# The ninth conv tap of layer 1, padded with zero weight rows from 64 to 128 contraction rows

## The chip, the cores and the metric

The kernel runs on one core of one Trainium2 chip. The metric is device time in microseconds (us). The kernel before takes 31222.33 us (median of 3 runs, 31212.81 to 31237.3). The engines are called as in the profile: PE is TensorE (matmul), PEld its weight load, DVE VectorE, ACT ScalarE, POOL GpSimd, SP SyncE.

## The reference

Eight images of 64 channels and 256x256 pixels go through two layers. Layer 0 is a convolution block with group norm and gates; the change doesn't touch it. Layer 1, the part at hand, cut to what matters:

```python
hidden = einsum('bchw,oc->bohw', group_norm(x), w_hidden)     # 64 -> 304 channels
hdw    = depthwise_conv_3x3(hidden, w_dw)                     # 304 channels
q, k, v, v_value = split(hdw, 4)                              # 76 channels each
qf, kf, vf = rfft2 of the 8x8 patches of q, k, v;  vf *= fft_param
# phases and amplitudes of qf*kf and vf mixed, three irfft2, three layer norms
x = x + einsum('bchw,oc->bohw', concat(v_value * out_j), w_proj)
```

## The kernel before

The 1x1 projection to 304 channels and the depthwise 3x3 are one convolution: for each of nine taps a weight matrix of 64 input channels by 304 outputs, `w_hidden` times that tap's depthwise weight. A matmul contracts over partitions. The 128 partitions hold two image rows' worth of the 64 channels (`ynorm[:, k, a]`: rows shifted by one against each other), so that one matmul does two taps. Three matmuls with the weights `WA` (L604) do six taps; one with `WB[:, 0]` (L605) does two; the ninth tap stands alone: `WB[0:64, 1]` (L606), with 64 partitions. These five matmuls write 128 pixels by 304 outputs into one PSUM bank; call that a block. In float32 the hardware runs each matmul as two passes, so the profile counts ten records in a block. Here `psum<-WB,arena 64*128` means 64 contraction rows, 128 pixels.

A step is one superblock of 8x64 pixels: four blocks. An image has 128 steps, eight images 1024. In a step PE runs, in this order: the six inverse DFT matmuls of three steps earlier (`idft`, L586 and L587), the four blocks (`conv`), twelve transposes (`transpose_cat`, L627), the six DFT matmuls (`dft`, L614, over three PSUM banks, so that the fourth waits until ACT has copied the first out), and the output projection (`project`, L636). All is written out by hand as one loop of eight steps; each engine runs its own list in order and waits on semaphores.

What the other engines do in a step, in the order of their lists, with the lines that matter:

- ACT: copies each conv block out of PSUM (`evacuate`, L765); behind the second block it squares the deviations (L795), behind the third the spectra (L800, L802); after the fourth it copies the transposes (L810), takes the logarithm of the norms (L813), and then copies the six DFT results (L819).
- POOL: three products with v_value (L880, wait on L795), the norms (L887, wait on L802), two sums of their logarithms (L891, L893), and v times its parameter (L897).
- DVE: in three steps of four one third of the next image row's normalisation (L1244; its first third waits for the row's DMA). Then it adds the projection to the output (`residual1`, L1234, waits on PE's `project` of the step before), the `spectra` (first instruction L1173), deviations and layer norm (L1198 to L1223), the guards (L1149, two instructions: the first over four planes, the second over two), the cross products (L1159, L1164, L1165) and the variances (L1205, L1208).
- SP: loads the next row for L1244, but only after the stored row of the residual add (L1234 of every fourth step) is out.

The logarithm L813 waits on POOL's L887, and the fourth DFT matmul waits on the copy L819 behind L813.

Of the kernel before, what the change touches and what calls it, by code (L numbers as in the profile page):

```python
# [48 lines left out]
def build(nc, B, io, out):  # L49
    ctx = ExitStack()  # L50
    with ctx:
        def sb(name, shape):
            return ctx.enter_context(nc.sbuf_tensor(name, shape, F32))

        def sem(name):
            return ctx.enter_context(nc.semaphore(name))
# [38 lines left out]
        WA = sb("WA", [128, 3, E4])  # L95
        WB = sb("WB", [128, 2, E4])
# [32 lines left out]
        def carve(parts, n):  # L129
            a = arena[0:parts, used[0]:used[0] + n]  # L130
            used[0] += n
            return a
# [5 lines left out]
        ynorm = carve(128, 2 * 2 * (W + 2) * P).rearrange("p (k a w r) -> p k a w r", k=2, a=2, r=P)  # L138
# [89 lines left out]
        conv_done = sem("conv_done")  # L228
# [225 lines left out]
        def _(pe):  # L454
            mm = nc.tensor.matmul
# [4 lines left out]
            for q in range(2):  # L460
                for j in range(3):
                    last = mm(psum[64 * q:64 * q + 64, 0, 0:1], pwT[0:64, j, :], dbc[0:64, j:j + 1],
                              start=(j == 0), stop=(j == 2))
# [3 lines left out]
            for k in range(6):  # L467
                mm(psum[:, 2 + k, 0:456], ones_row[:, :], wdrow[:, 456 * k:456 * k + 456],
                   start=True, stop=True).then_inc(p_setup, 1)
# [3 lines left out]
            with pe.Fori(0, B) as b:  # L473
# [68 lines left out]
                for ho in range(2):  # L542
# [3 lines left out]
                    for n in range(14):  # L546
                        a, dy = n // 7, n % 7
                        mm(psum[:, 4, 256 * ho:256 * ho + 256], band7[:, n, 128 - BAND_LO:256 - BAND_LO],
                           maps[:, a, ho, dy:dy + H], start=(n == 0), stop=(n == 13))
                    for n in range(14):  # L550
                        a, dy = n // 7, n % 7
# [37 lines left out]
                def conv(n, t, row):  # L589

                    k = (t // SBROW) % 2
                    if t % SBROW == 0:
                        pe.wait_ge(yp_done, b * PROWS + row + 1)
                    for q in range(BLK):
                        if 4 * t + q >= 2:
                            pe.wait_ge(hdw_done, b * 4 * NSB + 4 * n + (q - 1))
                        c0 = HW * (q // 2) + 32 * (t % SBROW) + 16 * (q % 2)
                        o = psum[:, q % 2, 0:E4]

                        def pixels(half, a, dx):  # L600
                            return ynorm[0:64 * half, k, a, c0 + dx:c0 + dx + 16, :].rearrange("p w r -> p (w r)")

                        for dx in range(3):
                            mm(o, pixels(2, 0, dx), WA[:, dx, :], start=(dx == 0), stop=False)  # L604
                        mm(o, pixels(2, 1, 0), WB[:, 0, :], start=False, stop=False)  # L605
                        mm(o, pixels(1, 1, 2), WB[0:64, 1, :], start=False, stop=True).then_inc(conv_done, 1)  # L606

                def dft(n, t):

# [30 lines left out]
                def layer1(m, s, g):  # L640
                    if 3 <= s < NSB + 3:
                        idft(m - 3, s - 3)
                    if s < NSB:
                        conv(m, s, m // SBROW if isinstance(m, int) else g * 2 + (s % LBODY) // SBROW)
                    if s >= 4:
                        transpose_cat(m - 4, s - 4, m, s)
                    if s < NSB:
                        dft(m, s)
                    if s >= 4:
                        project(m - 4, s - 4, m, s)  # L650
# [253 lines left out]
        def _(dve):  # L904
            v = nc.vector
# [42 lines left out]
            for q, row, other in ((0, 0, 3), (1, 4, 1)):  # L948
                v.tensor_copy(PW5[64 * q:64 * q + 64, 64 * q:64 * q + 64], pwT[64 * q:64 * q + 64, 2, :])
                half = slice(64 * q, 64 * q + 64)  # L950
# [16 lines left out]
            for q in range(2):  # L967
                v.tensor_tensor(WB[64 * q:64 * q + 64, 0, :], whT[64 * q:64 * q + 64],
                                wdb[64 * q:64 * q + 64, 6 + q, :], ALU.mult)
            v.tensor_tensor(WB[0:64, 1, :], whT[0:64], wdb[0:64, 8, :], ALU.mult)  # L970

            for matrix, factor in ((FR, -SCALE), (FI, -SCALE), (GR, SCALE ** -2), (GI, SCALE ** -2)):
                v.tensor_scalar(matrix[:, :], matrix[:, :], factor, None, ALU.mult)
# [368 lines left out]
```

## Time and profile before

| | |
|---|---|
| median of 3 runs | 31222.33 us |
| profiled execution | 31272.32 us, span 31270.7 us |
| PE busy | 27707.1 us, 89% |
| DVE, ACT, POOL busy | 82%, 54%, 39% |
| mean granted TensorE clock | 0.952 |

Busy PE is modelled (matmuls are pipelined), so 89% does not mean that PE is at its peak. In a timeline, the distance from one start to the next says how long a matmul holds PE; the duration of one record is longer, because it overlaps the next. "x6" at the end of a row means that six records in a row are merged. `[0.55 <-ACT arena L819]` at a row's end is the time the engine idled ahead of it and who ended that.

### The profile page before, as it was taken

The page shows a single profiled execution, that of the slowest core. Times are in us where ns is not written, and L with a number is a line of the kernel's source. Part 1 is how long each engine was busy: PE and PEld are TensorE (multiplying, and loading weights), DVE is VectorE, ACT ScalarE, POOL GpSimd, SP SyncE. Part 2 cuts the span into 40 slices and gives each one's busy share as a digit, 9 for nine tenths or more (in the row PEclk, how much of TensorE's full clock was granted, in tenths as well). Part 3 has the DMA queues.
Part 4 walks back from the last instruction along what each step waited for, and adds up shares of the span by engine and source line. Part 5 has one row for each costly group of instructions (what it writes and reads, how often), then busy time and mean ns, then how long its engine had stood idle before and what let it go on. Part 6 is the DMA issues. An engine that isn't in the chain of part 4 may idle for free.

```text
span 31270.7 us, 398411 instructions
## 1 busy us (share of the span) xinstructions
PE 27707.1 (89%) x108858; PEld 16166.8 (52%) x108858; DVE 25719.3 (82%) x38255; ACT 16897.8 (54%) x33368; POOL 12122.9 (39%) x8196
## 2 busy tenths in 40 slices
PE   7799987999879998799987999879998799987999
PEld 3455534555345554455544555445554455544555
DVE  7688876888778887788877888778887788877888
ACT  4455554555555555555554555545555555554555
POOL 1344413444134441344414444144441444414444
PEclk9899988999889998899988999989999899998999
DMA  1211112111121111211112111121111211112111
GB/s 25 67 37 37 34 23 67 36 37 34 25 69 37 35 32 24 69 37 37 31 24 69 37 37 31 24 69 37 37 31 23 70 36 37 33 22 70 37 37 31
DMA packets 1035091, 1236.21 MB, mean 40 GB/s; under 512 B 47658, under 2 KB 966806, under 8 KB 966934
## 3 DMA queue, kind: packets, MB, share of 16 engines
q1 hardware_dynamic: 1033623, 1222.66, 16.8%
q14 instruction: 1282, 10.50, 0.1%
q8 instruction: 186, 3.05, 0.0%
HBM read 951.54 MB, written 270.86 MB: 39 GB/s over the span
## 4 chain that ended last, share of the span: by engine, by line
issue 45%; PE 27%; POOL 18%; ACT 4%; DMA 3%; SPq 1%; DVE 1%; ACTq 1%; POOLq 1%; DVEq 0%
PE psum L604 9%; POOL arena L880 5%; POOL arena L887 5%; PE psum L606 4%; POOL arena L897 3%; PE psum L605 3%; PE psum L614 3%; PE psum L586 2%; DMA x_scratch<-arena 2%; POOL arena L893 2%; PE psum L636 2%; PE psum L587 2%; ACT arena L813 2%; POOL arena L891 2%; POOL arena L848 2%
## 5 line engine op out<-in xcount | busy, mean ns | idle before, releaser
L880 POOL TENSOR_TENSOR arena<-arena 128x304 f32<-128x304 f32 x3072 | 4271.3, 1415 | 9865.8 <-ACT arena L795 9865.8
L604 PE MATMUL psum<-WA,arena 128*128 128x304 f32 x24576 | 7294.8, 433 | 194.6 <-DVE arena L1244 194.6
L765 ACT ACTIVATE arena<-psum 128x304 f32<-128x304 f32 x4096 | 1737.6, 424 | 8637.7 <-PE psum L606 8637.7
L604 PEld LDWEIGHTS psum<-WA,arena 128*128 128x128 f32 x24576 | 4421.3, 190 | 2683.7 <-issue 1469.2
L1058 DVE SCALAR_TENSOR_TENSOR arena<-arena,tap_w 128x512 f32<-128x512 f32 x4096 | 3094.7, 756 | 145.4
L606 PE MATMUL psum<-WB,arena 64*128 64x304 f32 x8192 | 3180.3, 468 | 0.0
L605 PE MATMUL psum<-WB,arena 128*128 128x304 f32 x8192 | 2767.6, 419 | 0.0
L614 PE MATMUL psum<-arena,FI 128*80 128x304 f32 x6144 | 2138.3, 430 | 609.1 <-ACT arena L819 609.1
L848 POOL TENSOR_TENSOR arena<-arena 128x512 f32<-128x512 f32 x512 | 652.5, 1274 | 5122.7 <-ACT arena L703 5122.7
L819 ACT ACTIVATE arena<-psum 80x304 f32<-80x304 f32 x6144 | 2342.0, 415 | 407.9 <-PE psum L614 218.2
L1149 DVE SCALAR_TENSOR_TENSOR arena<-arena 80x1216 f32<-80x1216 f32 (+1 forms) x2048 | 2480.0, 1251 | 41.4 <-ACT arena L776 41.4
L887 POOL TENSOR_TENSOR arena<-arena 80x912 f32<-80x912 f32 x1024 | 2413.6, 2357 | 173.5 <-ACT arena L802 173.3
L1244 DVE TENSOR_SCALAR arena<-arena,cols 64x2048 f32<-64x2048 f32 (+1 forms) x768 | 1728.0, 2252 | 877.2 <-DMA arena<-x_scratch 868.9
L586 PE MATMUL psum<-arena,GR 80*128 80x304 f32 x6144 | 2209.0, 441 | 26.8 <-issue 26.8
L897 POOL TENSOR_TENSOR arena<-arena,param 80x608 f32<-80x608 f32 x1024 | 1831.6, 1789 | 931.1 <-ACT arena L819 930.6
L614 PE MATMUL psum<-arena,FR 128*80 128x304 f32 x6144 | 2115.5, 426 | 18.3 <-ACT arena L765 18.3
L587 PE MATMUL psum<-arena,GI 80*128 80x304 f32 x6144 | 2102.5, 424 | 0.0
L683 ACT ACTIVATE arena<-psum,cols 64x512 f32<-64x512 f32 (+1 forms) x3312 | 2078.3, 650 | 32.2
L606 PEld LDWEIGHTS psum<-WB,arena 64*128 64x128 f32 x8192 | 1206.7, 185 | 1688.5 <-issue 1688.5
L1159 DVE TENSOR_TENSOR arena<-arena 80x1216 f32<-80x1216 f32 x1024 | 2075.2, 2027 | 0.0
L479 PE MATMUL psum<-cols,consts 128*128 128x1 f32 x128 | 37.5, 362 | 2142.1 <-DVE cols L998 2084.8
L1234 DVE TENSOR_TENSOR arena<-arena,psum 128x256 f32<-128x256 f32 x1024 | 430.5, 420 | 1765.3 <-PE psum L636 1748.9
(162 smaller groups left out, 51735.8 us busy)
## 6 DMA issues: line engine op xcount, KB each, us to landing
arena<-x_scratch SPq DMA_DIRECT2D x1024, 512.0 KB, 8.2
arena<-in_x SPq DMA_DIRECT2D x512, 512.0 KB, 6.8
x_scratch<-arena SPq DMA_DIRECT2D x256, 512.0 KB, 6.9
arena<-x_scratch SPq DMA_DIRECT2D x512, 256.0 KB, 4.0
out<-arena SPq DMA_DIRECT2D x512, 256.0 KB, 3.3
arena<-band_scratch SPq DMA_DIRECT2D x8, 1344.0 KB, 6.3
band_scratch<-arena SPq DMA_DIRECT2D x1, 1344.0 KB, 4.8
x_scratch<-padrow SPq DMA_DIRECT2D x16, 64.0 KB, 2.0
```

The source lines that it names most:

```text
L586: mm(o, GR[:, :], z[:, 0, :], start=True, stop=False)
L587: mm(o, GI[:, :], z[:, 1, :], start=False, stop=True).then_inc(idft_done, 1)
L604: mm(o, pixels(2, 0, dx), WA[:, dx, :], start=(dx == 0), stop=False)
L605: mm(o, pixels(2, 1, 0), WB[:, 0, :], start=False, stop=False)
L606: mm(o, pixels(1, 1, 2), WB[0:64, 1, :], start=False, stop=True).then_inc(conv_done, 1)
L614: mm(psum[0:NF2, 2 + k % 3, 0:SBN], (FR, FI)[k % 2][:, :], hdw[:, t % 4, :, (k // 2) * E:(k // 2) * E + E], start=True, stop=True).then_in ...
L819: fn(spec[:, s % 2, c, :], psum[0:NF2, 2 + c % 3, 0:SBN], ACT.Copy).then_inc(ft_done, 1)
L880: last = tt(dev[:, (s - 3) % 2, j], dev[:, (s - 3) % 2, j], hdw[:, (s - 3) % 4, :, 3 * E:E4], ALU.mult)
L887: tt(n2[:, :, :], sv[:, :, 0, :], sv[:, :, 1, :], ALU.add).then_inc(n2_done, 1)
L897: tt(v, v, param[:, :].unsqueeze(1).to_broadcast([NF2, 2 * BLK, E]), ALU.mult).then_inc(vpar_done, 1)
L1058: i = v.scalar_tensor_tensor(o, rows, tap_w[:, k:k + 1], o, ALU.mult, ALU.add)
L1149: v.scalar_tensor_tensor(z, over[:, k0:k1, :].rearrange(flat), THR, z, ALU.subtract, ALU.min).then_inc(done, 1)
```

## The change

`WB[64:128, 1]`, which no matmul read before, is filled with zeros once in the setup, and the ninth tap's matmul takes all 128 partitions of weights and pixels. The upper 64 pixel rows (`ynorm[64:128, k, 1]`) are read by the matmul of L605 already; now they also meet the zero weights. The number and order of the instructions in the loops of all engines stay as they were; DVE has one memset more in the setup.

```diff
-                        def pixels(half, a, dx):
-                            return ynorm[0:64 * half, k, a, c0 + dx:c0 + dx + 16, :].rearrange("p w r -> p (w r)")
+                        def pixels(a, dx):
+                            return ynorm[:, k, a, c0 + dx:c0 + dx + 16, :].rearrange("p w r -> p (w r)")
 
                         for dx in range(3):
-                            mm(o, pixels(2, 0, dx), WA[:, dx, :], start=(dx == 0), stop=False)
-                        mm(o, pixels(2, 1, 0), WB[:, 0, :], start=False, stop=False)
-                        mm(o, pixels(1, 1, 2), WB[0:64, 1, :], start=False, stop=True).then_inc(conv_done, 1)
+                            mm(o, pixels(0, dx), WA[:, dx, :], start=(dx == 0), stop=False)
+
+                        for tap in range(2):
+                            i = mm(o, pixels(1, 2 * tap), WB[:, tap, :], start=False, stop=(tap == 1))
+                        i.then_inc(conv_done, 1)
...
             v.tensor_tensor(WB[0:64, 1, :], whT[0:64], wdb[0:64, 8, :], ALU.mult)
+            v.memset(WB[64:128, 1, :], 0.0)
```

## Rows read from the trace of the kernel before

**Rows 1.** Page, costliest groups: busy us, mean ns | idle before, releaser.

```profile
L606 PE MATMUL psum<-WB,arena 64*128 64x304 f32 x8192 | 3180.3, 468 | 0.0
L606 PEld LDWEIGHTS psum<-WB,arena 64*128 64x128 f32 x8192 | 1206.7, 185 | 1688.5 <-issue 1688.5
```

**Rows 2.** Timeline of PE, two blocks, rest of the step: start us, us, instruction.

```profile
2712.12 1.70 PE L604 MATMUL psum<-WA,arena 128*128 128x304 f32 x6
2713.65 0.68 PE L605 MATMUL psum<-WB,arena 128*128 128x304 f32 x2
2714.26 0.78 PE L606 MATMUL psum<-WB,arena 64*128 64x304 f32 x2
2714.97 1.80 PE L604 MATMUL psum<-WA,arena 128*128 128x304 f32 x6
...
2723.82 1.53 PE L627 MATMUL psum<-consts,arena 128*128 128x128 f32 x12
...
2727.47 0.74 PE L614 MATMUL psum<-arena,FI 128*80 128x304 f32 x2 [0.55 <-ACT arena L819]
...
2733.93 1.70 PE L604 MATMUL psum<-WA,arena 128*128 128x304 f32 x6
```

**Rows 3.** Timeline of POOL, the same step and the next.

```profile
2719.55 4.23 POOL L880 TENSOR_TENSOR arena<-arena 128x304 f32<-128x304 f32 x3 [10.13 <-ACT arena L795]
2723.75 2.36 POOL L887 TENSOR_TENSOR arena<-arena 80x912 f32<-80x912 f32 x1
...
2745.71 2.35 POOL L887 TENSOR_TENSOR arena<-arena 80x912 f32<-80x912 f32 x1
```

**Rows 4.** Timeline of DVE over six steps.

```profile
2709.06 0.42 DVE L1234 TENSOR_TENSOR arena<-arena,psum 128x256 f32<-128x256 f32 x1 [2.83 <-PE psum L636]
...
2717.99 2.12 DVE L1149 SCALAR_TENSOR_TENSOR arena<-arena 80x1216 f32<-80x1216 f32 x2
...
2728.71 2.16 DVE L1244 TENSOR_SCALAR arena<-arena,cols 128x2048 f32<-128x2048 f32 x1 [2.57 <-DMA arena<-x_scratch]
2730.94 0.42 DVE L1234 TENSOR_TENSOR arena<-arena,psum 128x256 f32<-128x256 f32 x1
...
2740.34 2.75 DVE L1149 SCALAR_TENSOR_TENSOR arena<-arena 80x1216 f32<-80x1216 f32 x2
...
2752.82 0.42 DVE L1234 TENSOR_TENSOR arena<-arena,psum 128x256 f32<-128x256 f32 x1 [0.77 <-PE psum L636]
2753.16 1.21 DVE L1173 TENSOR_TENSOR arena<-arena 80x304 f32<-80x304 f32 x1
...
2775.01 0.42 DVE L1234 TENSOR_TENSOR arena<-arena,psum 128x256 f32<-128x256 f32 x1 [2.55 <-PE psum L636]
2775.35 0.47 DVE L1173 TENSOR_TENSOR arena<-arena 80x304 f32<-80x304 f32 x1
...
2783.60 2.12 DVE L1149 SCALAR_TENSOR_TENSOR arena<-arena 80x1216 f32<-80x1216 f32 x2
...
2796.63 0.42 DVE L1234 TENSOR_TENSOR arena<-arena,psum 128x256 f32<-128x256 f32 x1 [4.90 <-PE psum L636]
...
2816.33 2.15 DVE L1244 TENSOR_SCALAR arena<-arena,cols 128x2048 f32<-128x2048 f32 x1 [2.97 <-DMA arena<-x_scratch]
2818.32 0.42 DVE L1234 TENSOR_TENSOR arena<-arena,psum 128x256 f32<-128x256 f32 x1
...
2827.81 2.75 DVE L1149 SCALAR_TENSOR_TENSOR arena<-arena 80x1216 f32<-80x1216 f32 x2
...
2849.61 2.75 DVE L1149 SCALAR_TENSOR_TENSOR arena<-arena 80x1216 f32<-80x1216 f32 x2
```

**Rows 5.** Timeline of PE, first steps of an image.

```profile
1142.49 3.22 PE L604 MATMUL psum<-WA,arena 128*128 128x304 f32 x6 [23.76 <-DVE arena L1244]
...
1191.30 0.74 PE L614 MATMUL psum<-arena,FI 128*80 128x304 f32 x2 [1.64 <-ACT arena L819]
```

**Rows 6.** One stretch of layer 1: busy us of PE, PEld, DVE, ACT, POOL, clock.

```profile
1146.00:2174.00 1028.00, 995.87 (x4079) 593.29 (x4080) 886.38 (x1216) 573.73 (x1206) 486.19 (x324) 1.00 0.15 35
```

## Prediction

> **What bounds the kernel now.** I read the page's costliest groups first, for the matmul that changes, then one stretch of layer 1, then the timelines of PE, POOL and DVE over the same steps. In the stretch PE is busy for 995.87 of 1028 us, DVE for 886.38, at full granted clock [rows 6]. That looks like PE alone, but two things speak against it: PE idles 0.55 us ahead of the fourth DFT matmul in a step that lasts 21.81 us (2712.12 to 2733.93), and ACT's copy releases it [rows 2]. So each step has a wait in which a chain through the other engines ends last, and a faster conv meets that chain.
>
> The chain, with times from the first step shown. DVE adds the residual at R = 2709.06, as soon as PE's projection is done; conv starts at T = R + 3.06 [rows 2, 4]. DVE reaches the guards at G = 2717.99, which is R + 8.93 [rows 4]. POOL's three products L880 start at 2719.55 (T + 7.43), after ACT's squares behind conv's second block; POOL's norms L887 end at N = 2723.75 + 2.36 = 2726.11 = G + 8.12 [rows 3]. The fourth DFT matmul starts 1.36 after N (logarithm, copy), the next conv 6.46 after that [rows 2].
>
> From G to N DVE and POOL take turns. In this step the two guards take 2.12 us; in the next 2.75, with N = 2745.71 + 2.35 = 2748.06, only 7.72 behind G = 2740.34 [rows 3, 4]. I read that as one thing: an instruction of one of them holds the other back. Where POOL's first product gets in ahead of the second guard, the guard waits, but one DVE instruction fewer (L1165) stands ahead of L887. I call these the long order (8.12) and the short order (7.72). The Trainium skill says so too, page "SBUF — State Buffer", section "SBUF: two separate sides": the port pair that VectorE and GpSimd share is an exclusive lock for a whole instruction, taken by whichever starts first. By that rule the sum is the chain below; without it, it would be the 600 us of the second rival.
>
> **The change part by part.** *The memset in the setup:* one DVE instruction in 31 ms, nothing.
>
> *The matmul itself.* Six L604 records take 1.53 us from start to start, 0.255 each; a pair with 128 rows is 0.51. L605 to L606 is 0.61, L606 to the next L604 0.71. A first block lasts 2.85 (2712.12 to 2714.97), the other three (2723.82 - 2714.97) / 3 = 2.95; ten records at 0.255 would be 2.55 [rows 2]. So changing from 128 to 64 rows and back costs 0.30 + 3 x 0.40 = 1.50 us a step. What it costs can be seen in the weight loads: those of L606 have 1688.5 us of idle time ahead of them, 0.2 us each over 8192, ended by no engine [rows 1]; they start only when the matmul ahead is through. With equal shapes I take 0.255 for all ten. Were PE all, 1024 x 1.50 = 1536 us would go.
>
> The Trainium skill has a rule against this, in "TensorE: Matmul & The Clock Gate", Part 3 on row and column tiling: a weight load overlaps matmuls in flight only when its row group differs. By it equal shapes would expose two more loads a block, 2 x 0.185 x 4096 = 1.5 ms slower (estimate). The trace disagrees: L604 to L604 and L604 to L605, with equal rows, stand 0.255 apart though every one has a load.
>
> *What the chain lets through.* The second block ends 0.6 to 0.7 us earlier, so POOL can start at about T + 6.8 instead of T + 7.43. The rest of PE's gain waits at the fourth DFT matmul. Step by step over the eight of a loop pass, from R to R (conv to conv less the same 3.06):
>
> - Step 0, now 21.88 (2709.06 to 2730.94). G is T + 5.87, its first guard ends near T + 7.2; POOL at 6.8 gets in: short order. The next conv would start at T + 5.87 + 7.72 + 1.36 + 6.46 = T + 21.41. But the next R needs the row load: L1244 starts 19.65 after R, when the DMA lands, and R follows L1244 by 1.99 (2816.33 to 2818.32) [rows 4]: 21.64, so -0.24.
> - Step 1: R now lies 0.23 later against conv, G at T - 2.83 + 9.40 = T + 6.57, still ahead of POOL: short order as now, 0. (If POOL came first, -0.40.)
> - Step 2, now 22.19 (2752.82 to 2775.01), the long order. In the short one it is what step 1 is, 21.88: -0.31.
> - Step 3, now 21.62; G is R + 8.59. Here L1173 ran free (0.47); after step 1 it took 1.21, since the short order delays DVE's variances and L1244, and these keep POOL busy into L1173 [rows 4]. With step 2 in the short order I expect that here too: 8.59 + 0.74 + 7.72 + 1.36 + 6.46 - 3.06 = 21.81, +0.19. Unblocked it would be 21.07, -0.55. I take the blocked one, because the nearest row with the same order ahead of it shows it.
> - Step 4, now 21.69 (2796.63 to 2818.32): the row load is the limit already (19.70 + 1.99): 0.
> - Step 5: conv would be 0.63 ahead, so G is T - 2.43 + 9.49 = T + 7.06, and POOL's first product comes before both guards. No row shows that; I take the same difference as between the two orders, -0.40, with 0 as the other end.
> - Steps 6 and 7: the short order already (guards 2.75 at 2849.61, and the like behind it [rows 4]): 0.
>
> Sum -0.24 - 0.31 + 0.19 - 0.40 = -0.76 in eight steps, 128 times: -97 us. Landings scatter, and a load that is the limit can only lose from that; I take -80 (a choice). In the first two steps of each image the chain isn't full yet and PE's idle time is short; there the 1.50 counts, 8 x 2 x 1.50 = 24 us. Together -104 us against the profiled 31272.3; I take it off the median, which is 50 us lower: 31118 us. The ends: all four open answers good, -0.24 - 0.40 - 0.31 - 0.55 - 0.40 = -1.90, -243 - 24 = -267; all bad, only step 0 gains and step 3 loses, -0.05, so about -6 in all, if the fill gives nothing.
>
> **The rivals.**
> 1. PE is the bound: 1536 us off, 29686. For it: 97% busy. Against: the 0.55 us at L614 would have to move away with conv; nothing in R to G depends on conv's length. 4%.
> 2. Only POOL's start counts, and the port is no lock: 0.6 x 1024 = 600 us off, 30620. Against: N - G has just the two values 8.12 and 7.72 in the rows, whatever POOL's start. 5%.
> 3. No change that can be told: the gains of steps 0, 2 and 5 are eaten by later steps (the load, L1173): within 0.2%, 62 us, which is about what a measurement of this kernel can tell. 21%.
> 4. Slower: PE's idle time ahead of the fourth DFT matmul grows from 0.55 to about 0.55 + 1.50 - 0.10 = 1.95 us, and the clock falls to half in some of these. For it: after 23.76 us of idling six L604 records took 3.22 us instead of 1.70 [rows 5]. Against: 1.64 us at the same place in an image's first steps [rows 5] lies in a stretch with the granted clock at 1.00 [rows 6]. Price: a step whose last 6.46 us run at half speed loses about 6.5 us; one step in ten so hit is 102 x 6.5 = 663 us, less the 104: 31780. It decides from one step in 60 on. 9%. (The weight-load rule above would be slower too, 32700; 1%.)
>
> **How the numbers follow.** The forecast (the chain lets 62 to 270 us through) has 60%, its own range 30950 to 31160. With rivals 1 and 2 faster has 0.69, same 0.21 (rival 3), slower 0.10 (rival 4 and the weight loads). The range for 8 in 10 is 30910 to 31250: it leaves out rivals 1, 2 and 4, some 20%, and takes in rival 3 up to 28 us slower than before.
>
> **What the profile after should show.** No 64-row groups; blocks 2.55 us long; weight loads of the ninth tap without idle time ahead; PE's wait at L614 between 1.3 and 2.3 us in nearly every step; L1149 pairs at 2.75 or with POOL's product in front, hardly any 2.12 in the steps 2 and 0; steps 3 longer than 21.62; L1244's DMA wait unchanged or longer. Steps of 20.3 us without idle at L614 would prove rival 1; a granted clock under 1.00 inside layer 1 rival 4.

## The result: 0.9% slower, where 0.3% faster was forecast

| | before | after |
|---|---|---|
| median of 4 runs | 31229.82 us (31212.81 to 31241.87) | 31500.15 us (31480.93 to 31569.63) |
| ratio | | 1.0091, 95% interval 1.0074 to 1.0108 |
| profiled execution's span | 31270.7 us | 31568.0 us |
| mean granted TensorE clock | 0.952 | 0.937 |

The forecast was 31118 us, the range 30910 to 31250. In the changed kernel lines of the conv and DFT code are two further down, those of DVE three: L606 is now one of the two taps of L607, the DFT L614 is L616, the copy L819 is L821, the guards L1149 are L1152, the residual add L1234 is L1237, the norms L887 are L889.

The page of the kernel after, costliest groups (columns as in [rows 1]):

```profile
L607 PE MATMUL psum<-WB,arena 128*128 128x304 f32 x16384 | 4867.5, 420 | 0.0
L616 PE MATMUL psum<-arena,FI 128*80 128x304 f32 x6144 | 2302.1, 458 | 1922.4 <-ACT arena L821 1922.3
L607 PEld LDWEIGHTS psum<-WB,arena 128*128 128x128 f32 x16384 | 3120.1, 190 | 1084.7 <-issue 9.2
L586 PE MATMUL psum<-arena,GR 80*128 80x304 f32 x6144 | 2235.5, 446 | 87.2 <-issue 87.2
```

The first and third rows answer to [rows 1]: no 64-row group is left, and what the ninth tap's weight loads had of idle time with "issue" as its end, 1688.5 us, has shrunk to 9.2 (the row now holds the loads of L605 as well; in all 1084.7 us of idle time stand ahead of its 16384 loads). The second row is where the gain went. PE idles 1922.4 us ahead of the fourth DFT matmul, 1.88 us a step (1922.4 / 1024). The same row of the kernel before reads:

```profile
L614 PE MATMUL psum<-arena,FI 128*80 128x304 f32 x6144 | 2138.3, 430 | 609.1 <-ACT arena L819 609.1
```

That is 0.59 us a step. So 1.28 of the 1.46 us that conv saved in a step (11.70 us before [rows 2], four blocks of 2.56 now) became idle time at this place. That alone costs nothing. But the mean FI matmul also takes 458 ns instead of 430, and the wait ahead of a matmul is not part of its duration.

The timeline of PE of the kernel after in two steps that follow each other, from the fourth DFT matmul on (start us, us, instruction, idle before and who ended it):

```profile
2342.04 0.74 PE L616 MATMUL psum<-arena,FI 128*80 128x304 f32 x2 [2.06 <-ACT arena L821]
2342.62 0.67 PE L616 MATMUL psum<-arena,FR 128*80 128x304 f32 x2
2343.13 0.68 PE L616 MATMUL psum<-arena,FI 128*80 128x304 f32 x2
2343.74 1.66 PE L638 MATMUL psum<-arena,WP 128*64 128x256 f32 x12
2345.33 0.78 PE L586 MATMUL psum<-arena,GR 80*128 80x304 f32 x2
...
2363.76 1.17 PE L616 MATMUL psum<-arena,FI 128*80 128x304 f32 x2 [1.98 <-ACT arena L821]
2364.72 1.22 PE L616 MATMUL psum<-arena,FR 128*80 128x304 f32 x2
2365.74 1.22 PE L616 MATMUL psum<-arena,FI 128*80 128x304 f32 x2
2366.89 1.87 PE L638 MATMUL psum<-arena,WP 128*64 128x256 f32 x12
2368.69 0.78 PE L586 MATMUL psum<-arena,GR 80*128 80x304 f32 x2
```

Both steps idle some 2 us. In the first the three pairs behind the gap go on at 0.51 to 0.58 us apiece, in the second 0.96 to 1.02: the same work at half the speed, until some 0.4 us into the projection. From the fourth DFT matmul to the inverse DFT it is 3.29 us in the one (2342.04 to 2345.33) and 4.93 in the other: 1.64 us more. The granted clock of these stretches of the kernel after (columns: window, us, busy us of PE, PEld, DVE, ACT, POOL, clock, DMA share, GB/s):

```profile
2348.90:2364.30 15.40, 13.42 (x60) 9.44 (x59) 15.12 (x21) 8.19 (x17) 7.87 (x5) 0.99 0.00 1
2364.30:2367.70 3.40, 3.40 (x12) 1.50 (x12) 0.03 (x1) 1.55 (x6) 1.03 (x3) 0.55 0.01 5
2367.70:2372.20 4.50, 4.50 (x24) 2.87 (x21) 3.13 (x7) 2.19 (x5) 1.26 (x1) 1.00 0.27 61
2327.10:2348.80 21.70, 19.64 (x90) 13.24 (x89) 21.26 (x28) 12.36 (x26) 11.05 (x7) 1.00 0.00 0
```

0.55 in the second row, 1.00 in the third: for about 3.4 us the clock is at or near its lower level, 1.2 GHz, and it comes back while PE is busy. Over a longer stretch of layer 1 (1300 to 2100) it is 0.97, where the kernel before has 1.00, as it has in [rows 6]:

```profile
1300.00:2100.00 800.00, 726.13 (x3144) 484.95 (x3143) 693.45 (x958) 439.83 (x927) 388.81 (x250) 0.97 0.16 36
```

The trace after has 236 such short drops in layer 1 (counted from the fifth step of each image on), the trace before none. Leaving out the first and last steps of each image (896 of 1024 remain), the steps sort like this:

| | steps | mean us | against 21.860 |
|---|---|---|---|
| before, undisturbed | 892 | 21.860 | |
| after, undisturbed | 659 | 21.676 | -121 us in all |
| after, with a short drop | 221 | 23.479 | +358 us |
| after, with a longer drop | 2 | 26.5 | +9 us |
| after, with PE's stop (below) | 14 | 31.08 | +129 us (before: 4 of 31.65, 39 us) |

With the first eight steps of each image, which are 3.3 us shorter together (162.0 to 158.7; 8 images, -26), the sum is -121 + 358 + 9 + 129 - 39 - 26 = +310 us; the spans differ by 297.

A part of what a drop costs its own step is won back in the steps behind it, so that the 121 us are not the padding's gain alone. Taken by half passes (steps 0 to 3 and 4 to 7 of the loop), 223 of the 224 have exactly one drop, apart from those at PE's stops; the 207 that have one short drop and nothing else last 88.49 us in the mean. In the kernel with four filling matmuls (below) 221 half passes have no drop and last 87.19. So a short drop costs the kernel about 1.3 us, and 1.8 us the step that it falls in.

PE's stops are another thing. At the end of a pass of the eight-step loop it stops twice, ahead of the inverse DFT's first record and behind it, and nothing that the trace shows releases it (timeline of PE, kernel after):

```profile
1473.01 1.66 PE L638 MATMUL psum<-arena,WP 128*64 128x256 f32 x12
1478.00 0.87 PE L586 MATMUL psum<-arena,GR 80*128 80x304 f32 x1 [3.33 <-issue]
1481.35 0.87 PE L586 MATMUL psum<-arena,GR 80*128 80x304 f32 x1 [2.48 <-issue]
1482.02 1.22 PE L587 MATMUL psum<-arena,GI 80*128 80x304 f32 x2
```

The matmuls behind it run at half speed for 10 to 14 us, and such a step takes 31 us. The kernel before has four of these, the kernel after 14. In the page they are the 87.2 us of idle time at L586, and the packets of the instruction queue (queue, kind: packets, MB, share):

```profile
q8 instruction: 276, 4.52, 0.1%
```

The kernel before has 186 packets: ten stops more, 90 packets more.

### The profile page after: what moved, and what is told of

It is laid out like the page before. It is cut to its first block, busy times and chain, and to the rows that moved or that the text cites. A ratio compares the mean times of both kernels' runs of the same rounds, so it can differ in the third digit from the quotient of the medians.

```text
span 31568.0 us, 398412 instructions
## 1 busy us (share of the span) xinstructions
PE 26608.5 (84%) x108858; PEld 17015.4 (54%) x108858; DVE 25879.9 (82%) x38256; ACT 16934.5 (54%) x33368; POOL 12510.5 (40%) x8196
## 4 chain that ended last, share of the span: by engine, by line
issue 60%; POOL 28%; ACT 4%; PE 3%; DMA 3%; SPq 1%; POOLq 1%; DVE 1%; ACTq 0%; DVEq 0%
POOL arena L889 8%; POOL arena L882 7%; POOL arena L899 5%; POOL arena L895 3%; ACT arena L815 3%; POOL arena L893 3%; DMA x_scratch<-arena 2%; POOL arena L850 2%; PE psum L564 1%; PE psum L532 1%; ACT arena L736 0%; SPq L384 0%; SPq L377 0%; PE psum L604 0%; POOLq L897 0%
## 5 line engine op out<-in xcount | busy, mean ns | idle before, releaser
L882 POOL TENSOR_TENSOR arena<-arena 128x304 f32<-128x304 f32 x3072 | 4675.6, 1548 | 9585.8 <-ACT arena L797 9585.8
L604 PE MATMUL psum<-WA,arena 128*128 128x304 f32 x24576 | 6994.2, 421 | 194.0 <-DVE arena L1247 194.0
L604 PEld LDWEIGHTS psum<-WA,arena 128*128 128x128 f32 x24576 | 4687.3, 191 | 1830.6 <-issue 217.5
L607 PE MATMUL psum<-WB,arena 128*128 128x304 f32 x16384 | 4867.5, 420 | 0.0
L616 PE MATMUL psum<-arena,FI 128*80 128x304 f32 x6144 | 2302.1, 458 | 1922.4 <-ACT arena L821 1922.3
L607 PEld LDWEIGHTS psum<-WB,arena 128*128 128x128 f32 x16384 | 3120.1, 190 | 1084.7 <-issue 9.2
L821 ACT ACTIVATE arena<-psum 80x304 f32<-80x304 f32 x6144 | 2341.2, 414 | 647.9 <-PE psum L616 498.2
L1152 DVE SCALAR_TENSOR_TENSOR arena<-arena 80x1216 f32<-80x1216 f32 (+1 forms) x2048 | 2598.8, 1309 | 30.0 <-ACT arena L778 30.0
L889 POOL TENSOR_TENSOR arena<-arena 80x912 f32<-80x912 f32 x1024 | 2431.8, 2375 | 183.6 <-ACT arena L804 178.7
L616 PEld LDWEIGHTS psum<-arena,FI 128*80 128x80 f32 x6144 | 824.1, 156 | 2996.4 <-ACT arena L821 2452.8
L586 PE MATMUL psum<-arena,GR 80*128 80x304 f32 x6144 | 2235.5, 446 | 87.2 <-issue 87.2
L616 PE MATMUL psum<-arena,FR 128*80 128x304 f32 x6144 | 2211.7, 443 | 38.1 <-ACT arena L812 19.9
L1237 DVE TENSOR_TENSOR arena<-arena,psum 128x256 f32<-128x256 f32 x1024 | 429.8, 420 | 2097.0 <-PE psum L638 2090.0
L638 PE MATMUL psum<-arena,WP 128*64 128x256 f32 (+1 forms) x12288 | 1881.6, 428 | 34.5 <-ACT arena L812 34.5
```

Source lines behind the costliest of these rows:

```text
L586: mm(o, GR[:, :], z[:, 0, :], start=True, stop=False)
L604: mm(o, pixels(0, dx), WA[:, dx, :], start=(dx == 0), stop=False)
L607: i = mm(o, pixels(1, 2 * tap), WB[:, tap, :], start=False, stop=(tap == 1))
L616: mm(psum[0:NF2, 2 + k % 3, 0:SBN], (FR, FI)[k % 2][:, :], hdw[:, t % 4, :, (k // 2) * E:(k // 2) * E + E], start=True, stop=True).then_in ...
L821: fn(spec[:, s % 2, c, :], psum[0:NF2, 2 + c % 3, 0:SBN], ACT.Copy).then_inc(ft_done, 1)
L882: last = tt(dev[:, (s - 3) % 2, j], dev[:, (s - 3) % 2, j], hdw[:, (s - 3) % 4, :, 3 * E:E4], ALU.mult)
```

## The experiments

Three theories stood at the start. A: the idle time ahead of the fourth DFT matmul drops the clock, and what is left of the gain is what the chain R, G, N of the prediction lets through. B: the other start times change the order in which DVE and POOL take turns, and that makes the loss. C: the stops at the loop's end are the loss. Medians, with the kernel before run beside each; short drops in layer 1 (from the fifth step of each image on; 3.4 us each, but 6.8 for 232 of those without the ninth tap and for one of those with four filling matmuls), and PE's stops, both from the profiled execution:

| | median us | before us | ratio, 95% interval | drops, stops |
|---|---|---|---|---|
| after | 31500.15 | 31229.82 | 1.0091, 1.0074 to 1.0108 | 236, 14 |
| after, a second profile | 31543.92 (1 run) | 31215.04 | | 228, 7 |
| one filling matmul | 31201.33 | 31215.96 | 0.9994, 0.9985 to 1.0003 | 95, 0 |
| four filling matmuls | 31150.78 | 31215.96 | 0.9979, 0.9970 to 0.9988 | 2, 2 |
| first two blocks padded | 31238.69 | 31215.96 | 1.0003, 0.9994 to 1.0012 | 11, 15 |
| last two blocks padded | 31247.72 | 31215.96 | 1.0010, 1.0001 to 1.0019 | 10, 5 |
| inverse DFT moved, 128 rows | 34109.89 | 31229.28 | 1.0921, 1.0902 to 1.0939 | 796, 0 |
| inverse DFT moved, 64 rows | 32096.16 | 31229.28 | 1.0279, 1.0261 to 1.0296 | 4, 0 |
| no ninth tap | 31773.23 | 31229.28 | 1.0174, 1.0157 to 1.0191 | 600, 0 |
| two products on POOL | 30352.77 | 31229.28 | 0.9719, 0.9703 to 0.9735 | 0, 0 |
| third product on DVE, 128 rows | 30493.05 | 31212.45 | 0.9768, 0.9755 to 0.9781 | 0, 2 |
| third product on DVE, 64 rows | 30969.60 | 31212.45 | 0.9920, 0.9907 to 0.9934 | 0, 0 |

**Filling the gap.** To the kernel after, matmuls are added that write the part of a PSUM bank that nothing reads (one, or with `range(4)` four), ahead of the fourth DFT matmul:

```diff
                     for k in range(6):
+                        if k == 3:
+                            for _ in range(1):
+                                mm(psum[:, 0, E4:512], ident, WA[:, 0, 0:512 - E4], start=True, stop=True)
```

One filling matmul:

> The changed kernel, and one more matmul (208 columns, an unread corner of a PSUM bank, about 0.35 us) ahead of the fourth DFT matmul of each step. Theory A (the chain through DVE and POOL lets some 0.2 us a step through, and PE's longer idling ahead of that matmul, 1.7 to 2.6 us, drops the clock in 237 of 1024 steps of the profile after, at about 1.9 us each): idle time down to 1.35 to 2.25 us, so drops remain in steps 1 and 5 of the loop at most (some 54); time about 31100 to 31200 us. Theory B (the loss is the new order of DVE's and POOL's instructions): 31500, unchanged. Theory C (the loss is PE's instruction stalls at the loop's end, 14 against 4 in the profiles): 31500, unchanged.

Four:

> The same with four such matmuls (1.4 us). Theory A: idle time 0.3 to 1.2 us, no drop of the clock in the steps of layer 1, granted clock there 1.00 but for the stalls at the loop's end; time about 31050 us, faster than the kernel before by some 180. Theory B: 31500. Theory C: 31500.

The page of the kernel with one, then of that with four (the DFT is L619 there):

```profile
L619 PE MATMUL psum<-arena,FI 128*80 128x304 f32 x6144 | 2201.5, 441 | 1594.3 <-ACT arena L824 1594.3
```

```profile
L616 PE MATMUL psum<-WA,consts 128*128 128x208 f32 x8192 | 1607.9, 339 | 0.0
L619 PE MATMUL psum<-arena,FI 128*80 128x304 f32 x6144 | 2137.5, 429 | 584.3 <-ACT arena L824 584.0
```

More work on PE makes the kernel faster: 299 us with one matmul (31500.15 to 31201.33), 349 with four. The four take 1.6 us of the gap, PE's idle time is back at 0.57 us a step, FI at 429 ns, and this is the timeline of PE in a step of that kernel:

```profile
2703.06 0.68 PE L619 MATMUL psum<-arena,FR 128*80 128x304 f32 x2
2703.57 1.57 PE L616 MATMUL psum<-WA,consts 128*128 128x208 f32 x8
2705.40 0.74 PE L619 MATMUL psum<-arena,FI 128*80 128x304 f32 x2 [0.27 <-ACT arena L824]
```

Two drops are left: one stands behind a stop of 3.58 us, the other behind 2.07 us of idle time ahead of the first DFT matmul (timeline of PE in the kernel with four), and behind that the pairs stand 0.9 to 1.0 us apart:

```profile
18424.16 1.09 PE L619 MATMUL psum<-arena,FR 128*80 128x304 f32 x2 [2.07 <-ACT arena L815]
```

So A holds, and B doesn't: the work of DVE and POOL is that of the kernel after, and the loss is gone. What is left, 65 us faster than before, is the padding's own gain; A had put it at 180, so the size was missed. With one matmul the idle time is 1.56 us in the mean, there are 95 drops where A had put some 54, and they all fall in steps 1 and 5 of the eight, which idle 2.0 to 2.1 us (medians); the other six have medians of 1.31 to 1.70. This kernel allows the comparison within one execution: its 130 half passes without a drop last 87.09 us, the 92 with one short drop 88.17.

**Padding half the blocks.** In the kernel after, `rows = 128 if q < 2 else 64` (or `q >= 2`):

```diff
-                        for tap in range(2):
-                            i = mm(o, pixels(1, 2 * tap), WB[:, tap, :], start=False, stop=(tap == 1))
-                        i.then_inc(conv_done, 1)
+                        mm(o, pixels(1, 0), WB[:, 0, :], start=False, stop=False)
+                        rows = 128 if q < 2 else 64
+                        mm(o, pixels(1, 2)[0:rows], WB[0:rows, 1, :], start=False, stop=True).then_inc(conv_done, 1)
```

The first two:

> The ninth tap padded to 128 rows in the first two blocks of a step only, 64 rows in the last two. POOL starts as early as in the changed kernel, PE has 0.8 us less to idle. Theory A: idle time ahead of the fourth DFT matmul 0.9 to 1.6 us, no drops, time about 31050 us as with four added matmuls. Theory B (order of DVE and POOL, the same here as in the changed kernel): 31500.

The last two:

> The ninth tap padded in the last two blocks only. POOL's start is that of the kernel before, PE idles about 0.8 us more than before (1.1 to 1.7 us). Theory A: nothing goes through the chain but the 0.17 us of two steps in eight whose copy of the transposes was last, no drops: 31150 to 31230 us. Theory B: 31230, the kernel before. A rival by which PE's own time counts: half of the change's effect, whatever the sign (31360).

Either half comes out where the kernel before is, and with 11 and 10 drops instead of 236. Neither half carries the loss; it starts when the two add up to an idle time that either half reaches in few steps only (78 and 41 of 896 idle 1.75 us or more, 458 in the kernel after). The times that A gave were missed, by 189 us for the first two blocks and by 18 for the last two. With the first two blocks padded the undisturbed steps gain (21.773 us against 21.860), and 15 stops, some 9 us each, eat it in the profiled run (31261.67 us). Its runs scatter from 31153 to 31272 us, the widest of the study; the lowest is where four filling matmuls are, but whether it had fewer stops isn't shown, since only one run has a profile.

Idle time ahead of the fourth DFT matmul against drops, in the traces of these kernels (short drops / steps; the steps with PE's stop are among the steps):

| idle, us | before | after | one filling | first two | last two |
|---|---|---|---|---|---|
| under 1.50 | 0 / 895 | 2 / 19 | 1 / 415 | 0 / 709 | 0 / 673 |
| 1.50 to 1.75 | 0 / 1 | 0 / 419 | 0 / 298 | 0 / 109 | 0 / 182 |
| 1.75 to 2.00 | | 83 / 116 | 17 / 59 | 11 / 78 | 8 / 40 |
| 2.00 to 2.75 | | 136 / 342 | 74 / 124 | | 1 / 1 |

The same idle time drops the clock in one step and not in the next, as the two steps of the timeline above show (2.06 without, 1.98 with). But no drop stands behind a gap under 1.75 us at this place, and above it they come in 14 to 72 of 100 steps. The three drops of the first row idled less than 0.1 us ahead of the fourth DFT matmul and 2.06 or 2.07 us ahead of the first, so the place doesn't matter; the next experiments show the same at the first DFT matmul. In layer 1 of all traces of this study, without the first and last eight steps of an image, every drop has a gap of at least 1.89 us beside it, and 1879 gaps of 1.50 to 1.75 us ahead of a DFT matmul passed without one.

**The inverse DFT moved into the gap.** In the kernel after, the six matmuls of the step before last go between the third and the fourth DFT matmul (`idft(m - 2, s - 2)`, and `dft` cut in two); the same move was made in the kernel before.

```diff
-                    if 3 <= s < NSB + 3:
-                        idft(m - 3, s - 3)
...
-                        dft(m, s)
+                        dft(m, s, range(3))
+                    if 2 <= s < NSB + 2:
+                        idft(m - 2, s - 2)
+                    if s < NSB:
+                        dft(m, s, range(3, 6))
```

In the kernel after:

> The changed kernel with PE's six inverse DFT matmuls (3.06 us) moved from the head of the next step to the place where PE idles, ahead of the fourth DFT matmul; they are those of two steps earlier instead of three. Theory A (POOL and DVE's chain bounds the step; idling there drops the clock): no idling over 1.75 us, no short drops of the clock; conv starts right behind the projection, so POOL's products come ahead of the guards; the steps then meet DVE's own work, about 21 us in three steps of four, and the row load, 21.65 in two of eight: about 20.8 to 21.3 us a step, 30250 to 30700 us. A rival by which PE's own work is the bound: the six matmuls cost the same anywhere, 31150 as with four added matmuls.

In the kernel before:

> The same move in the kernel before, the ninth tap with 64 rows. With the other run it gives the worth of the padding where PE doesn't idle in that place. Theory A: PE's work is 1.5 us longer here, about 20.8 us a step without any wait, so PE and the chain bound it together: 21.2 to 21.6 us a step, 30600 to 31000 us; the padding gives 200 to 400 us there instead of taking 270. Rival (padding is of itself slow, through the order of DVE and POOL): this kernel is the faster of the two.

Both missed. The gap did close, but another opened. The timeline of PE, with 128 rows and then with 64:

```profile
2707.33 1.52 PE L629 MATMUL psum<-consts,arena 128*128 128x128 f32 x12
2711.79 0.74 PE L616 MATMUL psum<-arena,FR 128*80 128x304 f32 x2 [2.93 <-ACT arena L814]
...
2715.95 0.68 PE L587 MATMUL psum<-arena,GI 80*128 80x304 f32 x2
2716.46 0.68 PE L616 MATMUL psum<-arena,FI 128*80 128x304 f32 x2
```

```profile
2707.47 0.74 PE L614 MATMUL psum<-arena,FR 128*80 128x304 f32 x2 [1.44 <-ACT arena L812]
```

The cause is in ACT's list (timeline of ACT, 128 rows): the copy of the fourth conv block stands behind the squares of the spectra L804, and these wait for DVE's guards L1154, which start at 2707.06 here, when conv is all but through.

```profile
2704.72 0.42 ACT L769 ACTIVATE arena<-psum 128x304 f32<-128x304 f32 x1
2709.13 1.22 ACT L804 ACTIVATE arena<-arena 80x1216 f32<-80x1216 f32 x1 [3.99 <-DVE arena L1154]
2710.25 0.69 ACT L806 ACTIVATE arena<-arena 80x608 f32<-80x608 f32 x1
2710.85 0.40 ACT L769 ACTIVATE arena<-psum 128x304 f32<-128x304 f32 x1
```

I had looked for the new wait at PE alone. Yet the pair says something: with 64 rows PE idles 1.44 us there and the clock stays at 1.00 in the stretch 1300 to 2100; with 128 rows it idles 2.93 and the clock is 0.91 there. The kernel with the shorter conv is 2014 us slower. Over the 896 steps it is 24.758 us against 22.684, 1858 us; the few undisturbed ones (22.945) would make 234 of that, the rest stands with the drops. Some of these last longer than 3.4 us here, 126 of them over 9 us.

**The ninth tap left out.** Each block has four matmuls; the ninth tap's share of the sum is missing.

```diff
-                        for tap in range(2):
-                            i = mm(o, pixels(1, 2 * tap), WB[:, tap, :], start=False, stop=(tap == 1))
-                        i.then_inc(conv_done, 1)
+                        mm(o, pixels(1, 0), WB[:, 0, :], start=False, stop=True).then_inc(conv_done, 1)
```

> The ninth tap is left out: two records fewer in every block, 2 us a step less work for PE than in the changed kernel, nothing else. Theory A: PE's idling ahead of the fourth DFT matmul grows from 1.7 to 2.6 us to about 3.5 to 4.5 us, and the clock falls in most steps: 31700 to 32600 us, slower than the changed kernel with less work. A rival by which the loss is no matter of PE's idling (order of DVE and POOL, instruction stalls): 31450 to 31500 or less.

A fifth of the conv's matmuls less, and 543.95 us slower than before, as A has it: 600 drops, 232 of them 6.8 us long. An undisturbed step takes 21.241 us, one with a drop 23.215. A's idle times of 3.5 to 4.5 us were wrong, though: PE idles 1.96 to 2.98 us ahead of the fourth DFT matmul (medians of six of the eight steps), and in the other two the first DFT matmul has a gap of its own, 2.94 us; behind it the pair takes 1.30 us instead of 0.74 (timeline of PE):

```profile
2376.14 0.74 PE L614 MATMUL psum<-arena,FI 128*80 128x304 f32 x2 [1.96 <-ACT arena L819]
...
2396.35 1.30 PE L614 MATMUL psum<-arena,FR 128*80 128x304 f32 x2 [2.94 <-ACT arena L810]
```

**The chain shortened.** If the chain from G to N bounds the step, then less on it must pay, and the padding must pay with it. In the kernel after, POOL does two of its three products:

```diff
-                        for j in range(3):
+                        for j in range(2):
                             last = tt(dev[:, (s - 3) % 2, j], dev[:, (s - 3) % 2, j], hdw[:, (s - 3) % 4, :, 3 * E:E4], ALU.mult)
```

> The changed kernel with POOL's third product with v_value (one of the three of L880 in the kernel before) left out. Theory A (guards, products, cross products and norms follow one another on DVE and POOL, one at a time): the norms end 0.7 us earlier, PE idles 0.7 us less (1.0 to 1.9 us), hardly any drops; steps 0 and 4 stay at the row load's 21.65: 30600 to 30900 us. Rival (DVE and POOL don't hold each other back; the squares on ACT are last): at most the drops of the clock go: 31150 or more.

30352.77 us, below the range: the mechanism held, the gain was larger than put, and all idle times are under 1.5 us, without a drop. Then the third product goes to DVE, behind its variances, with a semaphore of its own, so that nothing is left out; once in the kernel after, once in the kernel before:

```diff
+                    v.tensor_tensor(dev[:, t % 2, 2], dev[:, t % 2, 2], hdw[:, t % 4, :, 3 * E:E4],
+                                    ALU.mult).then_inc(vv3_done, 1)
...
+                    dve.wait_ge(vv3_done, b * NSB + n + 1)
```

> The changed kernel with the third of POOL's products moved to DVE, behind its variances, where DVE waits for PE or for the row load. Nothing is left out. Theory A: as with two products on POOL, the norms end about 0.7 us earlier and PE idles 1.3 us at most ahead of the fourth DFT matmul, so no drops of the clock; DVE's 0.48 us lie in its idle time in most steps: 30400 to 30700 us. Rival (the product costs the chain the same on DVE): 31150 or more.

> The same move in the kernel before, the ninth tap with 64 rows: what the padding is worth where the chain is shorter. Theory A: PE's 1.5 us a step more now stand against a chain that would leave it 0.5 to 1.3 us idle, so PE becomes the bound, about 21.3 us a step: 30650 to 30850 us, so the padding takes 100 to 400 us off there. Rival (padding costs by itself): this kernel is the faster.

30493.05 us with 128 rows: 2.3% faster than before, the fastest complete kernel of the study. With 64 rows it is 30969.60, a little above its range, so there the padding gains 477 us, more than the 100 to 400 expected. Timeline of POOL and then PE in the kernel with 128 rows, and of PE in that with 64:

```profile
2699.43 3.06 POOL L884 TENSOR_TENSOR arena<-arena 128x304 f32<-128x304 f32 x2 [8.55 <-ACT arena L799]
2702.66 3.09 POOL L891 TENSOR_TENSOR arena<-arena 80x912 f32<-80x912 f32 x1 [0.17 <-ACT arena L806]
```

```profile
2707.10 0.74 PE L617 MATMUL psum<-arena,FI 128*80 128x304 f32 x2 [1.24 <-ACT arena L823]
```

```profile
2719.38 0.74 PE L615 MATMUL psum<-arena,FI 128*80 128x304 f32 x2 [0.35 <-ACT arena L821]
```

With 64 rows nearly every step is 21.61 us (eight medians within 0.01) and PE idles 0.35, while ACT copies the transposes, takes the logarithm and copies a DFT result without a wait in between: there PE and this copying are the bound, and 0.40 us a block are worth something. With 128 rows the steps are 20.1 to 22.3 us (medians of the eight), the mean 21.19, and PE waits for the other engines again, 1.61 us at most ahead of the fourth DFT matmul.

**A second profile of after.** The kernel after once more, unchanged:

> The changed kernel once more, for a second profile. Theory A: again some 220 to 250 steps with a short drop of the clock, all of them behind idling of over 1.75 us. Theory C (PE's stalls at the loop's end make the loss): 14 to 16 steps of about 31 us again. If these stalls are chance, their number is another one and the time shifts by about 9 us for each, while the short drops stay.

228 short drops, as in the first trace, but 7 stops instead of 14; nine drops are over 9 us long, where the first trace had two. The page of this run:

```profile
q8 instruction: 213, 3.49, 0.1%
```

So the number of stops changes between executions of one kernel. The time was 26 us shorter (31543.92 against 31569.63 us profiled); by an estimate from the table of steps, seven stops fewer are worth 7 x 9.2 = 64 us, and seven longer drops more take 7 x 4.8 = 34 of that back. C made 129 - 39 = 90 us of the first profiled pair's 297, and isn't the main part.

## Why the prediction was wrong

By its own steps:

- *The matmul itself:* right in size. A block was to take 2.55 us; the timeline of PE after has blocks 2.56 apart:

```profile
2703.62 1.70 PE L604 MATMUL psum<-WA,arena 128*128 128x304 f32 x6
2705.16 1.19 PE L607 MATMUL psum<-WB,arena 128*128 128x304 f32 x4
2706.18 1.70 PE L604 MATMUL psum<-WA,arena 128*128 128x304 f32 x6
```

  The last chance of 1%, that equal shapes would expose weight loads, is refuted by the same rows. The size was right, but "changing from 128 to 64 rows and back" is not shown to be all of the cause: in the kernel before the two 64-row records of a block stand 0.36 us apart, though their shapes are equal (2714.26 in [rows 2] and this row, timeline of PE of the kernel before):

```profile
2714.62 0.42 PE L606 MATMUL psum<-WB,arena 64*128 64x304 f32 x1
```

  The Trainium skill states that changing the tiling mode drains the TensorE ("TensorEngine Tiling (Array Packing)", Key Properties). The 0.40 us a block would fit that, if 64 rows count as another mode; no run here shows whether they do.
- *What the chain lets through:* right in mechanism and nearly in size. Timelines of POOL and of DVE in the kernel after, the first step above (T = 2703.62) and the next (T = 2725.07):

```profile
2710.47 4.47 POOL L882 TENSOR_TENSOR arena<-arena 128x304 f32<-128x304 f32 x3 [9.55 <-ACT arena L797]
2714.91 2.34 POOL L889 TENSOR_TENSOR arena<-arena 80x912 f32<-80x912 f32 x1
...
2736.30 2.34 POOL L889 TENSOR_TENSOR arena<-arena 80x912 f32<-80x912 f32 x1
```

```profile
2709.14 2.12 DVE L1152 SCALAR_TENSOR_TENSOR arena<-arena 80x1216 f32<-80x1216 f32 x2
...
2730.93 2.75 DVE L1152 SCALAR_TENSOR_TENSOR arena<-arena 80x1216 f32<-80x1216 f32 x2
```

  POOL starts at T + 6.85 (6.8 forecast, 7.43 before), and from G to N it is 8.11 with guards of 2.12 us and 7.71 with 2.75: the long and the short order of [rows 3, 4], to 0.01 us. The size is read from the kernel with four filling matmuls, where no drop hides it. Its eight steps together are 174.37 us against 174.87 (means of the undisturbed ones): -0.50, where -0.76 was summed and -0.62 (80 us) taken. By step, from R to R as the prediction sums them: step 0 changed by -0.21 (-0.24 forecast; its median is the forecast 21.64, the row load's limit), 1 by +0.01 (0), 2 by -0.37 (-0.31), 3 by +0.11 (+0.19), 4 by +0.08 (0), 6 and 7 by nothing (0). Mis-sized was step 5, with -0.09 where -0.40 was taken, which no row showed: its guards start at T + 6.67 (median) and not at T + 7.06, so POOL's first product at T + 6.85 came behind the first guard in 93 of 112 steps. The first steps gave 21 to 26 us (24 forecast). That kernel's median is 65 us under before, 104 were forecast.
- *The idle time at the fourth DFT matmul:* right. 1.3 to 2.3 us in nearly every step was expected, 1.88 is the mean, and 749 of 896 steps lie between 1.3 and 2.3.
- *Rival 4 is the step that failed.* The sum of the forecast has no term for the clock; all of it was left to this rival. It said what happens: the idle time grows "to about 0.55 + 1.50 - 0.10 = 1.95 us, and the clock falls to half in some of these", and got 9%. What was held against it was "1.64 us at the same place in an image's first steps lies in a stretch with the granted clock at 1.00". That reading was true, and the traces now bear it out: up to 1.75 us there are no drops behind this gap, in 419 steps of this kernel alone. But it bears on 1.64 us and not on 1.95. The one row shown with a longer gap [rows 5] had half speed behind it, and the trace of the kernel before has much nearer ones: a stop of PE, just behind the stretch of [rows 6], and the clock behind it (timeline of PE, then a stretch with the columns as above):

```profile
2178.66 0.52 PE L586 MATMUL psum<-arena,GR 80*128 80x304 f32 x1 [3.62 <-issue]
```

```profile
2179.70:2189.90 10.20, 7.35 (x15) 4.97 (x16) 3.09 (x8) 0.50 (x1) 0.00 (x0) 0.50 0.82 190
```

  Between 1.64 without and 3.62 with, the forecast idle time lay beyond what had been seen to be harmless; nothing in the profile made it 9% rather than even odds.
- *Its price* was mis-sized the other way: 6.5 us a step, since the rest of the step was taken at half speed. The drop lasts 3.4 us and costs 1.64 us in the rows above, 23.479 - 21.676 = 1.80 in the mean, of which some 0.5 are won back behind it. The share of steps was 221 of 896, one in four, where one in ten was put. By the table of steps that is 358 us instead of 663; with the price right, rival 4 would have said 102 x 1.8 = 184 less 104, 80 us slower.
- *PE's stops at the loop's end* had no place in the prediction. The kernel before has four, 26.8 us of idle time at L586 in its page, and nothing there said that there would be more.

Shown: the drops are the main part of the loss, since taking the idle time away takes the loss away, and since half passes of one kernel differ by 1.1 us with a drop and without. Shown to be no cause: the order of DVE and POOL; with the new one the undisturbed steps are shorter than before. Stops add to the loss, 90 us of the 297 in the first profiled pair. Open: why a gap of some 1.9 us and more drops the clock in one step and not in the next, and what decides in which passes PE stops, 14 and 7 times in the two traces of this kernel, 15 with the first two blocks padded, and 0 to 5 times in the others.

## What to carry to other kernels

Before an engine's work is shortened off the critical path, work out how long TensorE will then idle in one piece, and look in the trace for the longest gap that the clock is known to have survived; a gap beyond it is a risk with a price, not a free wait. If the chain behind the gap can be shortened too, do that first, for the same padding was worth +270 us with the long chain and -477 us with the short one. Matmuls that nobody reads, put into the gap, are the test for it, and sometimes the cure.

## What the runs showed of the hardware

- TensorE's granted clock fell to half for 3.4 us behind gaps of some 2 us in a stream of matmuls that was otherwise dense: 219 of 458 steps of the kernel after with 1.75 to 2.75 us, none of 419 with 1.50 to 1.75. A drop costs its step 1.6 to 1.8 us, and the kernel about 1.3. Behind 2.75 to 3.0 us it fell in 454 of 622 steps without the ninth tap and in 842 of 896 with the inverse DFT moved.
- Less work was slower through it: 31773.23 us without the ninth tap against 31229.28 with it, and 34109.89 against 32096.16 for the moved inverse DFT.
- A float32 matmul of 304 columns is two records in the trace. With 128 rows of contraction, among equals, they stand 0.256 us apart; with 64 rows, among matmuls of 128, 0.35 to 0.36 us. The block of ten records took 0.40 us less with 64 zero rows added.
- PE stopped twice in a row (3.33 and 2.48 us) around a loop pass's first matmul, with no releaser in the trace, and each stop goes with some nine packets in the instruction queue q8: 142 or 150 packets where there is no stop, 168 with 2 (the third product on DVE), 176 with 2 (four filling matmuls, a longer program, where PE stopped once each time), 186 with 4, 195 with 5, 213 with 7, 276 with 14, 285 with 15. So it looks as if PE waited for its instructions there; why in these passes and not in others was not tried.
